# Retention and ternary FFN block: the transposed input of a tile loaded from memory and normalised by GpSimd, in place of TensorE transposes

## The edit

A second input, `xT`, holds `x` transposed tile by tile (features x tokens). From tile 3 on, SyncE loads it into `xT` and passes the normalisation's two numbers of each token (`norm0`: reciprocal root, and minus mean times it) through a 4 KB tensor in memory: one transfer writes them out (32 bytes of each partition), a second reads them back to all 128 partitions as `rows` (4 KB each, order token, number, chunk). GpSimd multiplies `xT` by the first and adds the second, in two operations on 127 partitions x 512 elements, after the first `hc_lo` of a step for the tile three ahead. The transposes into PSUM and ScalarE's copy of `xsT` go for those tiles. `xs` itself is still made by ScalarE, as other products read it. VectorE writes minus mean times root ahead of the FFN statistics instead of behind them.

```diff
...
-def sandwich(nc, x_dram, table_dram, attn_w_dram, ffn_w_dram, scales_dram, out_dram, hidden):
+def sandwich(nc, x_dram, xT_dram, table_dram, attn_w_dram, ffn_w_dram, scales_dram, out_dram, hidden):
     K = hidden // P
...
+    rows_dram = nc.dram_tensor("rows", (1, 2 * TOK), F32, kind="Internal").ap()
+    rows_of_tokens = rows_dram.rearrange("o (p k c) -> p (o k c)", k=2, c=CHUNKS)
...
+        xT = sb("xT", [P, TOK])
+        rows = sb("rows_all", [P, P, 2, CHUNKS])
         y = sb("y", [P, TOK])
...
+        norm0 = sb("norm0", [P, 2, CHUNKS])
...
         xs_done, xsT_ps, xsT_done = sem("xs_done"), sem("xsT_ps"), sem("xsT_done")
+        xT_loaded, rows_out, rows_in, xT_scaled = sem("xT_loaded"), sem("rows_out"), sem("rows_in"), sem("xT_scaled")
         y_ps, y_done = sem("y_ps"), sem("y_done")
...
+        LOADED = 3
         STEADY_BANKS = dict(x=ps_z[1][1], y=ps_z[1][1], outer=ps_att[1], scores=ps_att[1], r=ps_att[0], attn=ps_att[1])
...
+        def count_loaded(tile, per=1):
+            q, b = tile
+            return q * (2 * per) + (b * per + per - LOADED * per)
+        def loaded(tile):
+            return not isinstance(tile[0], int) or tile[0] * 2 + tile[1] >= LOADED
...
+            def load_transposed(tile):
+                if loaded(before(tile)):
+                    wait(sp, xsT_done, count(before(tile)))
+                sp.dma_start(xT[:], xT_dram[tile[0] * 2 + tile[1]]).then_inc(xT_loaded, 16)
+            def spread_rows(tile):
+                wait(sp, xs_bias, count(tile) - 2)
+                if loaded(before(tile)):
+                    wait(sp, rows_in, count_loaded(before(tile), 16))
+                sp.dma_start(rows_of_tokens, norm0[:].rearrange("p k c -> p (k c)")).then_inc(rows_out, 16)
+                wait(sp, rows_out, count_loaded(tile, 16))
+                wait(sp, xsT_done, count(before(tile)))
+                sp.dma_start(rows[:].rearrange("f p k c -> f (p k c)"), rows_dram.to_broadcast([P, 2 * TOK])).then_inc(rows_in, 16)
...
             load((1, 0))
+            load_transposed((1, 1))
             keep_x1(t0)
             load((1, 1))
+            spread_rows((1, 1))
             load((2, 0))
+            load_transposed((2, 0))
+            spread_rows((2, 0))
             keep_x1(t1)
...
                 load((q + 1, 1))
+                load_transposed((q + 1, 1))
+                spread_rows((q + 1, 1))
                 keep_x1((q, 0))
...
                 load((q + 2, 0))
+                load_transposed((q + 2, 0))
+                spread_rows((q + 2, 0))
                 keep_x1((q, 1))
...
             load((q + 1, 1))
+            load_transposed((q + 1, 1))
+            spread_rows((q + 1, 1))
             keep_x1((q, 0))
...
                     wait(pool, xs_done, count(before(tile)))
-                nc.gpsimd.tensor_tensor(rstd[:, i, :], var_eps[:, i, :], neg_half[:], ALU.pow).then_inc(ln_rstd[i], 1)
+                    if loaded(before(tile)):
+                        wait(pool, rows_out, count_loaded(before(tile), 16))
+                out = norm0[:, 0, :] if i == 0 else rstd[:, i, :]
+                nc.gpsimd.tensor_tensor(out, var_eps[:, i, :], neg_half[:], ALU.pow).then_inc(ln_rstd[i], 1)
...
+            def by_chunk(t):
+                return t[0:P - 1, :].rearrange("f (c p) -> f c p", c=CHUNKS)
+            def xT_normed(tile):
+                wait(pool, xT_loaded, count_loaded(tile, 16))
+                wait(pool, rows_in, count_loaded(tile, 16))
+                nc.gpsimd.tensor_tensor(by_chunk(xT), by_chunk(xT), rows[0:P - 1, :, 0, :].rearrange("f p c -> f c p"), ALU.mult).then_inc(xT_scaled, 1)
+                wait(pool, xT_scaled, count_loaded(tile))
+                wait(pool, scores_ps, count(before(tile)))
+                nc.gpsimd.tensor_tensor(by_chunk(xsT), by_chunk(xT), rows[0:P - 1, :, 1, :].rearrange("f p c -> f c p"), ALU.add).then_inc(xsT_done, 1)
...
                 gelu_low(tile, 2, 2)
+                xT_normed(after(ahead2))
...
                 gelu_low(tile, 0, 2)
+                if not is_number(tile, TILES - 3):
+                    xT_normed(after(ahead2))
                 gelu_low(tile, 1, 2)
...
                     last = nc.scalar.activation(xs[b][:, c, 0:P - 1], x_in[b][:, c, 0:P - 1], ACT.Identity,
-                                                bias=neg_mr[:, 0, c:c + 1], scale=rstd[:, 0, c:c + 1])
+                                                bias=norm0[:, 1, c:c + 1], scale=norm0[:, 0, c:c + 1])
                 last.then_inc(xs_done, 1)
...
                 gelu(tile, 2, 1)
-                xsT_copied(ahead2)
                 x2T_rounded(ahead1)
...
                     last = nc.vector.tensor_scalar(xs[b][:, c, 0:P - 1], x_in[b][:, c, 0:P - 1], mean_var[:, 0, c, 0:1],
-                                                   rstd[:, 0, c:c + 1], sub, mult)
+                                                   norm0[:, 0, c:c + 1], sub, mult)
                 last.then_inc(xs_done, 1)
...
                 wait(dve, ln_rstd[0], count(tile))
-                nc.vector.scalar_tensor_tensor(neg_mr[:, 0, :], mean_var[:, 0, :, 0], -1.0, rstd[:, 0, :], mult, mult).then_inc(xs_bias, 1)
+                nc.vector.scalar_tensor_tensor(norm0[:, 1, :], mean_var[:, 0, :, 0], -1.0, norm0[:, 0, :], mult, mult).then_inc(xs_bias, 1)
...
                 x2_normed(ahead1)
+                if ahead3 is not None:
+                    xs_scaled_mean(ahead3)
                 ffn_stats(behind)
                 x2T_low(ahead1)
-                if ahead3 is not None:
-                    xs_scaled_mean(ahead3)
                 state_chain(ahead2)
...
                     for c in (2 * h, 2 * h + 1):
-                        last = nc.vector.tensor_scalar(out(c), source(c), mean_var[:, i, c, 0:1], rstd[:, i, c:c + 1], sub, mult)
+                        last = nc.vector.tensor_scalar(out(c), source(c), mean_var[:, i, c, 0:1],
+                                                       norm0[:, 0, c:c + 1] if i == 0 else rstd[:, i, c:c + 1], sub, mult)
                     last.then_inc(done[h], 1)
...
                 wait(pe, xsT_done, count(tile))
+                if loaded(tile):
+                    wait(pe, silu_done, count(before(before(tile)), K))
+                    wait(pe, r_done, count(before(tile)))
                 nc.tensor.matmul(att_bank(tile, "y")[:], a[:], xsT[:], start=True, stop=True).then_inc(y_ps, 1)
...
                     wait(pe, x1_done, count(before(tile)))
+                wait(pe, xs_done, count(tile))
                 for c in range(CHUNKS - tile[1]):
...
                     x2_transposed(ahead1)
-                    xs_transposed(ahead2)
                     hidden_layer(tile, 3, 1)
...
         "x": a["attn_x"].reshape(batch * seq, d),
+        "xT": a["attn_x"].reshape(batch * seq // TOK, TOK, d).transpose(0, 2, 1),
         "table": decay_tables(),
```

## What the kernel has to compute

```python
def _layernorm(x, axis=-1, eps=1e-05):
    m = jnp.mean(x, axis=axis, keepdims=True)
    v = jnp.var(x, axis=axis, keepdims=True)
    return (x - m) / jnp.sqrt(v + eps)
...
    def _L0_attn_ref(x, Wq, bq, Wk, bk, Wv):
        q = jnp.einsum('bsh,oh->bso', x, Wq) + bq
        k = jnp.einsum('bsh,oh->bso', x, Wk) + bk
        v = jnp.einsum('bsh,oh->bso', x, Wv)
        D = decay_mask(seq_len, GAMMA, x.dtype)          # 0.96875 ** (i - j) for i >= j, else 0
        scores = jnp.einsum('bqh,bkh->bqk', q, k) * D[None]
        return jnp.einsum('bqk,bkh->bqh', scores, v)
...
    def _L0_ffn_ref(x, w1_w, w1_s, w2_w, w2_s, h1_w, h1_s, h2_w, h2_s, w3_w, w3_s):
        h = jax.nn.silu(_tlin(x, w1_w, w1_s)) * _tlin(x, w2_w, w2_s)
        h = jax.nn.gelu(_tlin(h, h1_w, h1_s), approximate=False)
        h = jax.nn.gelu(_tlin(h, h2_w, h2_s), approximate=False)
        return _tlin(h, w3_w, w3_s)
    x = x + _layernorm(_L0_attn_ref(_layernorm(x, axis=-1), ...), axis=-1)
    x = x + _layernorm(_L0_ffn_ref(_layernorm(x, axis=-1), ...), axis=-1)
```

## Baseline

| | before |
|---|---|
| median of 3 runs | 459.73 us (459.55 to 459.77) |
| the profiled execution's own time | 459.58 us |
| its span | 457.8 us |
| granted TensorE clock | 0.989 |
| TensorE busy | 438.4 us (96%) |
| VectorE busy | 360.7 us (79%) |
| ScalarE busy | 329.2 us (72%) |
| GpSimd busy | 216.3 us (47%) |
| DMA | 15.88 MB, mean 35 GB/s |

### One profiled run, no edit

The page is one execution under the profiler, slowest core; times in us unless marked ns, Lnnn a source line. Parts: engine busy times, 40 slices in busy tenths (PEclk is TensorE's granted clock), DMA queues, the critical chain, the costliest instruction groups (busy, mean ns, idle before and its releaser), DMA issues.

```text
span 457.8 us, 7945 instructions
## 1 busy us (share of the span) xinstructions
PE 438.4 (96%) x2298; PEld 367.0 (80%) x2298; DVE 360.7 (79%) x1075; ACT 329.2 (72%) x597; POOL 216.3 (47%) x194
## 2 busy tenths in 40 slices
PE   7698999999999999999999999999999999999893
PEld 6576878888888888888888888888888888887682
DVE  5777897978879797888878787887878787887525
ACT  3557488677877877787787778778777778767662
POOL 2565154354726435472643547264454635344442
PEclk9979999999999999999999999999999999999998
DMA  8200000201010020101001010100101010100101
GB/s 290 90 1 24 1 24 1 69 4 46 24 47 23 3 66 0 46 23 46 23 23 45 0 46 23 46 23 33 36 0 46 25 47 1 47 0 1 47 0 49
DMA packets 20262, 15.88 MB, mean 35 GB/s; under 512 B 1040, under 2 KB 17808, under 8 KB 19984
## 3 DMA queue, kind: packets, MB, share of 16 engines
q1 hardware_dynamic: 19664, 15.21, 10.1%
q10 hardware_dynamic: 576, 0.41, 0.4%
HBM read 7.48 MB, written 4.19 MB: 26 GB/s over the span
## 4 chain that ended last, share of the span: by engine, by line
PE 86%; DVE 5%; ACT 3%; issue 2%; POOL 2%; DMA 1%; POOLq 0%; DVEq 0%; ACTq 0%
PE ps_h L1050 46%; PE ps_z L1050 18%; PE ps_att L1007 3%; PE ps_att L1018 3%; PE ps_att L1028 3%; PE ps_z L981 2%; PE ps_att L1020 2%; PE ps_z L992 2%; PE ps_att L999 2%; PE ps_att L981 1%; PE ps_z L1038 1%; DVE gate L737 1%; DVE h_a L745 1%; POOL rstd L315 1%; DVE ha_lo L665 1%
## 5 line engine op out<-in xcount | busy, mean ns | idle before, releaser
L482 ACT ACTIVATE h_g<-ps_h,scales 128x512 f32<-128x512 f32 x127 | 87.2, 687 | 54.5 <-PE ps_h L1050 54.1
L321 POOL TENSOR_TENSOR hc_lo<-h_g,hc_hi 128x512 fp32r<-128x512 f32 x47 | 60.5, 1287 | 99.1 <-ACT hc_hi L484 71.2
L1050 PE MATMUL ps_h<-hb_hi,w_hi 128*128 128x512 f32 (+1 forms) x256 | 101.9, 398 | 1.7 <-ACT hc_hi L484 1.7
L1050 PE MATMUL ps_h<-ha_lo,w_hi 128*128 128x512 f32 x256 | 100.5, 393 | 1.4 <-DVE ha_lo L665 0.8
L1050 PE MATMUL ps_h<-ha_hi,w_hi 128*128 128x512 f32 x256 | 101.6, 397 | 0.0
L1050 PE MATMUL ps_h<-hb_lo,w_hi 128*128 128x512 f32 (+1 forms) x256 | 99.4, 389 | 0.0
L315 POOL TENSOR_TENSOR rstd<-var_eps,neg_half 128x4 f32<-128x4 f32 x63 | 63.7, 1011 | 43.3 <-DVE var_eps L662 40.0
L665 DVE TENSOR_TENSOR ha_lo<-h_a,ha_hi 128x512 fp32r<-128x512 f32 x61 | 54.1, 887 | 18.3 <-ACT ha_hi L470 18.3
L321 POOL TENSOR_TENSOR hb_lo<-h_g,hb_hi 128x512 fp32r<-128x512 f32 x48 | 61.7, 1286 | 11.7 <-ACT hb_hi L484 11.7
L470 ACT ACTIVATE ha_hi<-h_a 128x512 fp32r<-128x512 f32 x64 | 40.6, 635 | 27.8 <-DVE h_a L745 27.8
L464 ACT ACTIVATE tanh_z<-ps_z,half_s 128x512 f32<-128x512 f32 x63 | 43.4, 689 | 20.4 <-PE ps_z L1050 20.4
(11 more groups left out here) (169 smaller groups left out, 757.2 us busy)
## 6 DMA issues: line engine op xcount, KB each, us to landing
x_in<-in_x SPq DMA_DIRECT2D x15, 256.0 KB, 2.8
x_late<-x SPq DMA_DIRECT2D x15, 256.0 KB, 2.4
out<-result SPq DMA_DIRECT2D x15, 256.0 KB, 2.6
w_raw<-in_ffn_w SPq DMA_DIRECT2D x2, 1024.0 KB, 8.7
w_raw<-in_ffn_w SPq DMA_DIRECT2D x1, 512.0 KB, 5.8
x_in<-in_x SPq DMA_DIRECT2D x2, 128.0 KB, 3.0
w_raw<-in_ffn_w SPq DMA_DIRECT2D x1, 256.0 KB, 9.9
out<-result SPq DMA_DIRECT2D x2, 128.0 KB, 2.6
```

What stands on the lines that cost most here:

```text
L321: nc.gpsimd.tensor_tensor(lo[:, m, :], h_g[m][:], hi[:, m, :].bitcast(F32), ALU.subtract).then_inc(lo_done, 1)
L482: nc.scalar.activation(h_g[m][:], ps_h[m % 2][:], ACT.Gelu, scale=s_m).then_inc(done, 1)
L1050: return nc.tensor.matmul(out, w, half if exact else half.bitcast(F32), start=start, stop=stop)
```

## Expected

TensorE was taken as the bound, busy 96% of the span. A stall of about 0.5 us a tile against a gain of 0.36 gave 0.14 x 12 = 1.7 us slower: 461.4 us, range 454.5 to 468.

## Measured

Change in run time: +0.89%.

The changed kernel takes 463.85 us as the median of four runs (462.82 to 464.24), the kernel before 459.74 us: ratio 1.0089, 95% interval 1.0077 to 1.0101. That is 4.1 us slower; the forecast was 461.4 us, slower, in the range 454.5 to 468.

What follows compares the result with a forecast made beforehand.

Steps and rivals of the forecast that it cites:

- GpSimd's operations, forecast as 1.9 us each: Two 128x512 GpSimd operations between the first two `hc_lo`: 1.9 us each if strided reads take half again as long, ending at 217.7.
- The forecast's strongest way to the other side: Strided GpSimd operations take 1.3 us each, hold `ha_lo` for nearly nothing, whole gain stays: 455.0 us; faster had chance 0.42.
- VectorE held, and 0.9 to 1.2 us late behind it: VectorE's `ha_lo` at 216.44 held until GpSimd ends at 217.7; everything behind it 0.9 to 1.2 us late, up to `x2`.
- A stall of 0.5 us at the transposes of `x2`: TensorE transposes `x2` with 0.5 us slack; VectorE's lateness leaves a stall of about 0.5 us a tile.
- The gain, 0.36 us a tile: TensorE gets back 0.36 us a tile from the missing `xs` transposes in 13 tiles, 4.7 us in all.
- The transfers: Loads start some 10 us before use and cost nothing if each takes about 2.8 us, like the load of `x_in`.

## Review

### Why the direction was right and the size too small

**The main cause.** GpSimd's two new operations of 127x512 hold VectorE's third `ha_lo` of each step: it starts inside the second of them, ends only after it, and takes 1.73 us instead of 0.69. VectorE's list is 0.88 us late from there and 0.3 us of that is free, so TensorE stalls for 0.59 us at its last product of `ha_lo`. Up to the next transposes it has lost 0.86 us in every second step and 0.60 us in the others. That is more than the 0.48 us that the missing transposes give back. The experiments bear it out. With the two operations cut to 127x4, so that the transposed input stayed unnormalised and all else was in place, the kernel took 452.93 us (ratio 0.9863 to the kernel before on that chip). What tips the balance is that the pair reads `rows` with a stride of 32 bytes: with unit stride, the numbers coming in the wrong order, the operations were 0.35 us shorter each, VectorE was only 0.13 us late, and the kernel took 454.99 us (ratio 0.9904) where the changed kernel took 463.85 us (ratio 1.0089).

**GpSimd's operations, forecast as 1.9 us each, with an end 1.2 us later than without the stride.** Measured 2.09 and 1.64 us, 3.7 us together, so the sum was right and the split was not. The first holds 0.45 us in which VectorE ends its own `ha_lo`: cut to 127x4 it still took 0.65 us and the second only 0.20. The stride itself makes each 0.35 us longer (1.74 to 2.09, 1.28 to 1.64), 28% of the second, so the pair ends 0.7 us later by it. The Trainium skill (GPSIMD Engine Reference, Performance pitfalls for Q7 kernels) puts reads with a step over 8 bytes at about 50% more; the direction agrees, but these runs have it at 28%, with one of the two inputs strided. The forecast's strongest way to the other side, operations without that price and 455.0 us, is about what the kernel with unit stride did.

**VectorE held, and 0.9 to 1.2 us late behind it.** The mechanism was right, and the size at the low end: 0.88 us, and 0.8 us in every second step. The Trainium skill (GPSIMD Engine Reference, Key points) says that GpSimd shares its SBUF interfaces with VectorE and contends with instructions that have two SBUF inputs or use a two-port mode. The rows agree: `ha_lo`, two SBUF inputs, was held; with the statistics moved ahead of it, the `bn_stats` from PSUM ran inside the same GpSimd operation in 0.89 us.

**A stall of 0.5 us at the transposes of `x2`.** The place was wrong. The forecast looked for slack only there and found 0.5 us. The last `ha_lo`, which goes to TensorE 6 us earlier, had only 0.3 us, and TensorE stalled there: 0.82 us between two starts that are 0.23 us apart otherwise. The matmuls from there to the next transposes lost almost 0.3 us more, which the forecast did not have. At the transposes of `x2` themselves the steady steps then lost nothing; `x2` was done 0.49 us ahead of them.

**The gain, 0.36 us a tile.** Too small: removing a group from the middle of a series is worth the distance between groups, 0.43 us, and the step that had no pair on GpSimd was 0.48 us shorter. The stall was forecast too small as well (0.5 us, where 0.6 and 0.86 us alternate), and the two errors cancel in part: 2.79 us over 11 steps is 0.25 us a step, where 0.14 was forecast. In that the sign is partly luck: the forecast stall of 0.5 us against the measured gain of 0.48 us would have been a tie.

**The first step, not in the forecast.** It costs 1.94 us, nearly half of the whole loss. There the pair stands in GpSimd's list ahead of a reciprocal root, which starts 2.55 us late. The `x2` that needs the root starts 1.4 us late, is held for another 0.9 us by GpSimd's next `hb_lo`, and TensorE waits 1.69 us for it. With this one tile left to TensorE the kernel took 462.00 us (ratio 1.0054 against 1.0089), and the wait was gone. The forecast took one steady step for all of them.

**Was it GpSimd's own lateness in the steady steps?** No. Its second `hc_lo` does start late, but it ends at 221.89, and TensorE's first product of any `hc_lo` comes at 226.04, behind the stall. Behind it GpSimd idles for 0.60 us until VectorE's `var_eps` is there, and VectorE does not wait for GpSimd between the held `ha_lo` and the last one. And with the statistics put ahead of the held `ha_lo` on VectorE, GpSimd's pair unchanged, the kernel took 461.14 us (ratio 1.0039). That is less than half of the 5 to 8 us that were expected of it, because the hold moved to the next operation of VectorE's list that is subject to it, a `var_eps` of 128x4 that took 1.17 us, and VectorE was still 0.60 us late.

**The transfers.** They cost nothing, as forecast: 512 KB to all partitions landed 3.6 us after its issue, about 5 us before use, and the kernel with the two operations cut to 127x4 had all of them.

The stall alternates, 0.59 us in one step and 0.36 us in the next, because VectorE does so in the kernel before already: its last `ha_lo` has 0.34 us of slack in one step and 0.52 us in the next. Why it does is open; no run was made for it.

### What to carry to other kernels

Work given to GpSimd is not free because GpSimd is idle: some of VectorE's operations (here the subtractions of two SBUF tiles and the `tensor_scalar` operations on SBUF, small ones too, but not `bn_stats` and `bn_aggr`) stand still until it has ended. So see which of them fall into it, and take the smallest slack of all that TensorE reads behind them. Make the GpSimd operation short first, with unit stride on every operand; here 0.35 us an operation decided between 1% faster and 0.9% slower. And look at the first and last steps of a software pipeline by themselves, since the same operation can stand ahead of something urgent there.

### What the runs showed of the hardware

- A VectorE operation of 128x4 can cost more than an unheld one of 128x512 (0.69 us) while GpSimd runs: with the statistics moved ahead of `ha_lo`, `var_eps` took 1.17 us instead of 0.29. It started at 219.04, just inside GpSimd's `hc_lo` (218.89 to 220.18), and ended with it. The place mattered more than the size.
- Not every operation of VectorE on SBUF was held: four `bn_aggr` (128x2 from 128x6, SBUF to SBUF) took 0.38 us in that run, begun inside a GpSimd operation, as they do elsewhere.
- The hold works in both directions: a GpSimd operation of 127x4 took 0.65 us while a held VectorE operation came to its end, and the same size 0.20 us otherwise. In the changed kernel the held `ha_lo` ran after 220.19, between two GpSimd operations, and GpSimd's next `hc_lo` took 1.68 us and not 1.29.
- An operation of 128x4 that the change moved to another place in VectorE's list (minus mean times root) fell into a GpSimd operation there and took 1.24 us instead of 0.15. The kernel with the pair cut to 127x4 has it too, and gained from its missing transposes all the same.
- GpSimd's fp32 `tensor_tensor` of 127x512 takes 1.28 us with unit strides and 1.64 us when one input is read every 32 bytes.
